# When GpSimd blanks the padded head columns: after VectorE's centring instead of beside it

### What does this kernel compute?

```python
def _layernorm(x, axis=-1, eps=1e-05):
    m = jnp.mean(x, axis=axis, keepdims=True)
    v = jnp.var(x, axis=axis, keepdims=True)
    return (x - m) / jnp.sqrt(v + eps)
...
        qkv = jnp.einsum('bsi,oi->bso', x, w_qkv)
        q, k, v = jnp.split(qkv, 3, axis=-1)
        q, k, v = (to_heads(q), to_heads(k), to_heads(v))
        logits = jnp.einsum('bhsd,bhtd->bhst', q, k) * scale
        logits = jnp.where(mask, logits, neg_inf)
        probs = jax.nn.softmax(logits, axis=-1)
        out = jnp.einsum('bhst,bhtd->bhsd', probs, v)
...
    x = x + _L3_attn_a_ref(_layernorm(x, axis=-1), ...)
    x = x + _L3_ffn_ref(_layernorm(x, axis=-1), ...)
    x = x + _L3_attn_b_ref(_layernorm(x, axis=-1), ...)
    x = x + _L3_ffn_ref(_layernorm(x, axis=-1), ...)
```

### What does the change do?

GpSimd's wait ahead of the five memsets is for the fourth centred tile instead of for rstd.

```diff
     def pool(po):
         yield from n_.pool(po)
-        yield po.wait_ge(s.rstd, 1)
+        yield po.wait_ge(s.centred, NT)
         po.memset(b.wide_q[:, :, :, D:], 0.0).then_inc(s.blank)
         po.memset(c.wide_k[:, :, :, D:D + 1], 1.0).then_inc(s.blank)
         po.memset(c.wide_k[:, :, :, D + 1:], 0.0).then_inc(s.blank)
```

### What did one profiled run look like?

How to read it: one execution, slowest core, us unless ns; L and a number is a source line. 1 busy time by engine, 2 the same in 40 slices (tenths; PEclk the granted TensorE clock), 3 DMA queues, 4 the chain that set the end, 5 groups by cost and what they waited for, 6 DMA issues and landing times. The chain is left out here.

```text
span 3233.5 us, 41136 instructions
## 1 busy us (share of the span) xinstructions
PE 2634.1 (81%) x15734; PEld 1707.1 (53%) x15734; DVE 2104.3 (65%) x4051; ACT 1429.0 (44%) x2577; POOL 578.4 (18%) x482
## 2 busy tenths in 40 slices
PE   5789897884878578989788689769878989778888
PEld 1267674452675224757454458459755455444554
DVE  6977887879988998888788675451264243552331
ACT  5533336774533553333477663340134335334342
POOL 2700001218760163000122064000010100000000
PEclk8999898996986699999889899569879999789899
DMA  3000001110000000000211200008200000000000
GB/s 146 0 1 1 1 1 33 40 34 4 1 1 1 0 1 32 1 1 1 76 40 40 66 1 2 0 1 273 86 1 2 1 1 1 7 1 1 1 2 7
DMA packets 51924, 73.18 MB, mean 23 GB/s; under 512 B 5776, under 2 KB 41360, under 8 KB 51088
## 3 DMA queue, kind: packets, MB, share of 16 engines
q1 hardware_dynamic: 51728, 70.56, 7.1%
HBM read 52.32 MB, written 1.44 MB: 17 GB/s over the span
## 5 line engine op out<-in xcount | busy, mean ns | idle before, releaser
L108 PEld LDWEIGHTS ps<-held_ffn,hidden 128*128 128x128 f32 x2304 | 299.4, 192 | 160.6 <-issue 110.4
L121 ACT ACTIVATE grown<-ps,bias_grown 128x512 f32<-128x512 f32 x288 | 197.9, 687 | 340.1 <-PE ps L108 333.6
L108 PE MATMUL ps<-held_ffn,hidden 128*128 128x128 f32 x2304 | 308.1, 277 | 24.4 <-DVE hidden L135 23.9
L129 POOL TENSOR_TENSOR qk<-conv,held_const 128x512 f32<-128x512 f32 x64 | 93.8, 1467 | 981.0 <-DVE conv L135 981.0
L135 DVE SCALAR_TENSOR_TENSOR conv<-conv_in,held_l1a,conv 128x512 f32<-128x512 f32 x288 | 228.5, 804 | 40.4 <-ACT conv L121 33.0
L129 POOL TENSOR_TENSOR long<-long,product 128x512 f32<-128x512 f32 x136 | 202.2, 1509 | 131.2 <-ACT product L121 123.6
L135 DVE SCALAR_TENSOR_TENSOR hidden<-ps,bias_kept,grown 128x512 f32<-128x512 f32 x288 | 211.6, 745 | 4.2
L132 DVE TENSOR_SCALAR grown<-grown,bias_fallen 128x512 f32<-128x512 f32 x288 | 140.1, 486 | 95.2 <-ACT grown L121 92.8
L159 POOL MEMSET wide_q<- 128x1536 f32 x8 | 11.0, 1378 | 978.9 <-ACT rstd L121 978.9
L129 POOL TENSOR_TENSOR part<-state,c_rows 128x512 f32<-128x512 f32 x128 | 163.1, 1302 | 97.3 <-issue 57.0
L138 DVE TENSOR_REDUCE wide_q<-ps 128x4 f32<-128x512 f32 (+1 forms) x128 | 114.4, 950 | 94.8 <-PE ps L108 94.7
(11 more groups left out here) (442 smaller groups left out, 5717.1 us busy)
## 6 DMA issues: line engine op xcount, KB each, us to landing
ring<-lags SPq DMA_DIRECT2D x64, 512.0 KB, 4.5
turned<-conv SPq DMA_DIRECT2D x256, 64.0 KB, 2.0
held_ffn<-in_ffn SPq DMA_DIRECT2D x1, 4690.0 KB, 19.0
held_l1a<-in_l1a SPq DMA_DIRECT2D x2, 2120.0 KB, 15.9
held_l3f<-in_l3f SPq DMA_DIRECT2D x1, 2824.0 KB, 12.4
held_rows<-in_rows SPq DMA_DIRECT2D x1, 1044.5 KB, 8.3
out<-x SPq DMA_DIRECT2D x4, 256.0 KB, 2.6
held_const<-in_const SPq DMA_DIRECT2D x1, 785.0 KB, 4.6
```

The source lines that it names most:

```text
L108: return self.sent(self.real.matmul(out, lhsT, rhs, **kw), cost, 0.15)
L121: return self.sent(self.real.activation(out, a, func, **kw), cost)
L129: return self.vector(self.real.tensor_tensor(out, a, b, op), columns(out))
```

### How long did it take before?

| what | us |
|---|---|
| time, median of 3 | 3211.99 |
| the profiled execution: time | 3234.81 |
| the profiled execution: span | 3233.5 |
| TensorE matmul busy | 2634.1 (81%) |
| VectorE busy | 2104.3 (65%) |
| ScalarE busy | 1429.0 (44%) |
| GpSimd busy | 578.4 (18%) |
| VectorE adds the bias rows to qkv, 128x1536, beside the memsets (at 2390.20) | 1.74 |
| the same add of the other stream, no memset beside it (at 2397.47) | 1.76 |
| stretch 2377 to 2405 (two small-heads layers begin): TensorE busy of 28.00 | 16.02, granted clock 0.62 |
| stretch 2920 to 2987 (mostly the network behind): TensorE busy of 67.00 | 59.04, granted clock 1.00 |

### What was predicted before the run?

The prediction took the short chains feeding TensorE in the eight small-heads layers as the bound: 14.7 us at most from six centrings, less some 2, plus 1, a gain of about 14 us: 3198 us, range 3191 to 3207.

### Did it help?

New time over old: 0.9959, so close to no change.

The changed kernel takes 3200.03 us (median of 20 runs, 3191.65 to 3213.5) beside 3213.52 us for the kernel before in the same comparison (20 runs): a ratio of 0.9959, 95% interval 0.9945 to 0.9973. That is 13.5 us less, 8.7 to 17.7 us by the interval.

A forecast was written before the change was run, and what follows sets the result against it.

The forecast's parts named there:

- the six centrings on the chain: Small-heads layers: six of eight centrings, 21.2 us in sum, less 6 x 1.08 = 6.5 us, give 14.7 us at most.
- two corrections: To the 14.7 us: some 2 us off for moved memsets meeting the other stream, 1 us added for TensorE's granted clock.
- The two layers that were put down as hidden or mostly hidden: Two of eight small-heads centrings, one behind TensorE work of the other stream, one mostly so; left out of the sum.
- the first tile get in while the next three wait for the memsets: Small-heads centring beside the blanking: first tile enters, next wait until a memset ends; four take 3.0 to 4.45 us.
- 2 us for memsets that now meet the other stream: Two places where moved memsets meet the other stream's centring or softmax scaling: some 2 us taken off the gain.
- 1 us for TensorE's granted clock: Shorter TensorE gaps may spare time at the lower granted clock (0.62 over the first two layers): 1 us added.

### Why was the prediction right?

The kernel went from 3213.5 to 3200.0 us because VectorE's centring of four tiles no longer waits for GpSimd's long memsets. Beside them it took 2.76 to 4.50 us in the eight small-heads layers, ahead of them it takes 1.11 or 1.12 us, and in six of the eight layers it stood on the chain that sets the end. With the memsets left beside the centring and only the centring's form changed (the scale as a second tensor), it took 1.14 us, and the time fell to 3204.5 us beside 3213.5 (ratio 0.9967, interval 0.9952 to 0.9981). With the memsets moved but a foreign instruction of 1.75 us put into each centring, which then took 2.78 us, the time was 3211.7 us. With both remedies at once, nothing was gained beyond either: 834.5 us from the first small-heads centring to the end, as with each alone.

**The sum.** The prediction added the six centrings on the chain, took off the undisturbed 1.08 us each, and came to 14.7 us at most, to about 14 us after two corrections, and to 3198 us. Measured: 13.5 us, and 3200.0 us. The lengths of the centrings were read rightly: a second execution of the kernel before had 3.06, 3.13, 4.51, 3.13, 3.14 and 3.13 us on those six, 13.4 us over six times 1.11. The two layers that were put down as hidden or mostly hidden cost about what was thought: the third nothing (17.36 or 17.37 us from its centring to the fourth's, long or short), the eighth 0.7 us of its 1.65 us.

**What each of the six gave.** The prediction let each of the six give back the whole of its excess. Layer by layer that does not hold, and the sum came out near by terms that are off in both directions, which is partly luck. From the start of one centring to the start of the next (from the eighth to the end of the span), the second execution of the kernel before took 0.8, 0.8, 0.0, 5.4, 3.2, 3.1, 2.8 and 0.7 us more than the changed kernel, 16.8 us in all. Its centrings were longer by about 2.0 us, by 3.4 us in the fourth layer and 1.7 us in the eighth. So the first two layers gave 1.6 us for 4.0 us: in the first, TensorE was busy for the other stream until 2368.50 us in the changed kernel, 0.5 us after the short centring's end; and over both layers its 1263 matmuls kept it busy for 159.4 us there (granted clock 0.95), beside 158.0 us (0.96). The fourth to the seventh layer gave 14.5 us for 9.5 us of centring: from the fourth centring to the seventh the same 2647 matmuls kept it busy for 327.7 us at a granted clock of 0.94 in the changed kernel, and 335.2 us at 0.92 in the kernel before.

**Who waits.** The prediction had the first tile get in while the next three wait for the memsets. That was wrong. With only one memset left beside the centring, the first two instructions ended 1.47 and 1.54 us after its start, just behind the memset of 1.38 us: nothing got in, although VectorE's record starts 0.01 us earlier. Two centrings then pass between one memset and the next. In two layers of the first execution of the kernel before, even the first pair came behind the second of the three large memsets, 2.91 and 2.98 us after its start, and the centring took 4.50 us. These lines of the fourth layer show it (timeline of the kernel before, the first two centrings and the second large memset):

```profile
2583.08 2.98 DVE L132 TENSOR_SCALAR stream_a<-x,moments,rstd 128x128 f32<-128x128 f32 x2 [0.48 <-ACT rstd L121]
2584.57 1.35 POOL L159 MEMSET wide_k<- 128x1472 f32 x1
```

Why nothing passed behind the first memset there is not shown; in the fifth layer the same kernel took 4.50 us in one execution and 3.13 us in the other. So the centring takes as long as the memsets ahead of its second pair, which is why memsets cut into four, 0.4 to 0.6 us each, no longer stretched it (1.12 to 1.16 us). The sum didn't suffer, since it was made from measured durations.

The Trainium skill's page "SBUF — State Buffer", section "Who interferes with whom", says that an instruction of VectorE with one input, in a mode that uses both port pairs, and an instruction of GpSimd exclude each other for a whole instruction, while one with two inputs collides only with a GpSimd instruction that reads. The runs agree: 1.14 us for the two-input form beside memsets, which read nothing, and 3.05 us for the other. The mode of an instruction stands in no trace. Not every single-input instruction is held: four that take the statistics took 0.87 us beside the third large memset (at 2381.51 us in the kernel before) and 0.86 us with none beside them (at 3046.24).

**The collisions that move.** The prediction took off 2 us for memsets that now meet the other stream. They do meet it: in the seventh layer stream A's centring, right behind stream B's, went from 2.11 to 3.27 us, and in the fifth a softmax scaling from 0.35 to 1.36 us. The first stands on the chain that ended last: TensorE waited 0.92 us for stream A's second tile (timeline of the changed kernel), ahead of stream B's projection.

```profile
2958.13 1.12 DVE L132 TENSOR_SCALAR stream_b<-x,moments,rstd 128x128 f32<-128x128 f32 x4 [0.85 <-ACT rstd L121]
2959.16 3.27 DVE L132 TENSOR_SCALAR stream_a<-x,moments,rstd 128x128 f32<-128x128 f32 x4
...
2960.96 0.69 PE L111 MATMUL ps<-held_const,stream_a 128*128 128x128 f32 x2 [0.92 <-DVE stream_a L132]
```

With the memsets cut, stream A's centring took 1.10 us at that place, and stream B's projection began 2.5 us after the start of stream B's centring instead of 3.3 us; but it ended only 0.3 us earlier, and the stretch from the first small-heads centring to the end was 834.4 us, beside 834.5 us with the collisions. So the 2 us were too much: the traces show no cost in the whole stretch.

**The clock.** The prediction added 1 us for TensorE's granted clock. By the traces that was too small, and it varies. From the first small-heads centring to the end TensorE's 5392 matmuls kept it busy for 718.7 and 720.8 us in two executions of the kernel before, 710.9 us in the changed one. In the fourth layer the sixteen transposes of the other stream that follow the long centring took 3.46 and 3.01 us in the kernel before, at granted clocks of 0.54 and 0.63, and 1.91 us at 1.00 in the changed one. In the second layer the projection took 5.28 us in one execution of the kernel before and 2.85 us in the other. Over the whole of that stretch, the two executions of the kernel before differ from the changed kernel by 21.2 and 16.8 us, where the excess of the six centrings is 14.8 and 13.4 us. The rest goes with the clock, but the traces do not separate what the clock gave from what TensorE's work for the other stream hid. By the traces, then, both corrections made the forecast gain of 14 us too small; the timed gain of 13.5 us is nearer to it, and its interval, 8.7 to 17.7 us, holds 14 and 16.8 alike. Why the median lies at 13.5 is not shown; one cause of scatter is the part ahead of the first small-heads centring, which no run changed and which took 2356 to 2378 us in the eight traces.

### What carries over to other kernels?

A VectorE instruction with one tensor input and two scalars per row (tensor_scalar, fp32, between on-chip tiles) that starts beside a long GpSimd memset waited for the memset's end here, and the profile shows the wait as busy time: compare the mean time of the same instruction in a stretch where GpSimd is idle. Where it stands on the chain, three remedies came to the same stretch here: start the memsets behind it, give it a second tensor input, or cut the memsets until two of them fit into the time that the instructions take anyway. A delay ahead of TensorE must be priced with the granted clock of what follows and with the other stream's work that TensorE has meanwhile, not by its length alone: centrings 2.0 us longer cost between nothing and 3.2 us here.

### What had not been expected of the hardware

- The record of an instruction that is kept out includes its wait: 1.47 us for a centring that takes 0.35 us undisturbed.
- Two centrings pass between two memsets, at either length of the memsets: they ended 0.08 and 0.15 us behind a memset of 1.38 us, 0.08 and 0.17 us behind one of 0.42 us. It is not certain: where the centring took 4.50 us, none passed behind the first memset.
- Cutting the memsets moved the waiting to GpSimd: the four pieces of wide_q (128x384) took 1.78 to 1.94 us beside the centring, 1.38 us in one piece; two or three of the four pieces took 0.55 to 0.59 us, the first 0.42 us.
- The projection behind a centring takes more or less by its clock: the same eight matmuls took 2.85 us behind a centring of 1.1 us (granted clock 1.00), 4.30 us behind 2.11 us (0.66), and 5.28 or 5.49 us behind 3.13 or 2.78 us (0.54 and 0.51), though once 2.85 us behind 3.13 us.
